# A three-layer decoder block on one core: residual loads begun when the projection is done, a second late batch, an earlier silu, bfloat16 marks and one more expert pair

## The edit

- ScalarE at k = 6 does conv_silu(6, 7) ahead of high. TensorE does turn_x(2) and turn_x(3) ahead of round 7 instead of after it.
- The four loads of x2 are issued by ScalarE, ahead of row 15, after the projection's last round and the stores of batches 0 to 13. Batches 14 and 15 are stored to a buffer of their own, `x1_late`, and loaded from there: batch 14 by ScalarE after row 15, batch 15 by SP.
- The marks are made by VectorE alone, for eight q in one instruction, in bfloat16. A token's number is split into a high and a low part (`height`, `within`), which fill two tables side by side, 144 columns of a bfloat16 product. POOL works out the tiles' experts meanwhile; `more` is worked out after the marks. The identity matrix for `experts` is made in `route`.
- The first two gathers and weights take their numbers straight from the table. The loop runs one pair further, over two tiles that hold only dummies, in place of the steps after the loop. TensorE reads a tile's expert number a step sooner.

```diff
@@ mamba, ScalarE
             def row(n, u, ssm, ahead, load):
                 m, v = n + 1, 1 - u
+                if not ahead:
+                    act.wait_ge(filled, 16 * LATE)
+                    act.wait_ge(stored, 16 * (BATCH - LATE))
+                    act.wait_ge(proj, ROUNDS * BATCH)
+                    rows = io["x1"].rearrange("(h j) b d -> (j b) h d", j=GROUP)
+                    for a in range(0, NG, AT_ONCE):
+                        act.dma_start(keep["x2"][:, a:a + AT_ONCE, :], rows[:, a:a + AT_ONCE, :]).then_inc(keep["x1_most"][TT * a // NG], 16)
...
+                    if ahead and k == 6:
+                        conv_silu(m, v, 6, 7)
                     if ssm:
                         high(n, k)
...
                         if k == 6:
-                            conv_silu(m, v, 6, 7)
                             z_silu(m, 6)
...
             each_row(nc.scalar, row)
+            for t in range(TT):
+                act.wait_ge(stored, 16 * (BATCH - 1))
+                act.wait_ge(keep["x1_most"][t], 16 * NG // TT // AT_ONCE)
+                late_rows(act, 0, t)
@@ mamba, SP
+            def late_home(n):
+                late = isinstance(n, int) and n >= BATCH - LATE
+                return io["x1_late"][n - BATCH + LATE] if late else io["x1"][:, n, :]
...
-            sp.wait_ge(proj, ROUNDS * BATCH)
             sp.wait_ge(keep["padded"], 64)
-            rows = io["x1"].rearrange("(h j) b d -> (j b) h d", j=GROUP)
-            sp.wait_ge(filled, 16)
-            for a in range(0, NG, AT_ONCE):
-                sp.dma_start(keep["x2"][:, a:a + AT_ONCE, :], rows[:, a:a + AT_ONCE, :]).then_inc(keep["x1_most"][TT * a // NG], 16)
             for u in range(2):
                 load_ke(sp, io, keep, u, u)
                 load_toep(sp, io, keep, u, u)
...
                 hold(sp, keep["last_stored"][t], 16, sp_held)
-                sp.dma_start(keep["x2"][BATCH - 1::BATCH, hs, :],
-                             io["x1"].rearrange("(h j) b d -> j h b d", j=GROUP)[:, hs, BATCH - 1, :]).then_inc(keep["x1_last"][t], 16)
+                sp.wait_ge(keep["x1_most"][t], 16 * NG // TT // AT_ONCE)
+                late_rows(sp, 1, t)
@@ mamba, TensorE
+                        if k == 7:
+                            turn_x(m, v, 2)
+                            turn_x(m, v, 3)
                         round_of(m, k)
                         if k == 5:
                             turn_x(m, v, 0)
                             turn_x(m, v, 1)
-                        if k == 7:
-                            turn_x(m, v, 2)
-                            turn_x(m, v, 3)
@@ route, TensorE and VectorE
+                g, u, i = q // AT_ONCE, q // AT_ONCE % DEEP, q % AT_ONCE
+                if i == 0:
+                    pe.wait_ge(marked_at, MARKS * (g + 1))
+                nc.tensor.matmul(table[:, 0:2 * TILES], is_place[:, u, i, :], worth[:, u, i, :, :].rearrange("p w t -> p (w t)"),
+                                 start=q == 0, stop=q == TOPK * NG - 1).then_inc(table_mm, 1)
...
+            for g in range(BATCHES):
+                u = g % DEEP
+                wait_for(dve, table_mm, AT_ONCE * (g - DEEP + 1))
+                nc.vector.tensor_tensor(is_tile[:, u, :, :], *against(number_b[:], tile_b[:], g, TILES), ALU.is_equal).then_inc(marked_at, 1)
+                nc.vector.tensor_tensor(is_place[:, u, :, :], *against(number_b[:], place_b[:], g, P), ALU.is_equal).then_inc(marked_at, 1)
+                dve.wait_ge(marked_at, MARKS * g + 1)
+                _, high = against(number_b[:], height_b[:], g, TILES)
+                nc.vector.tensor_tensor(worth[:, u, :, 0, :], is_tile[:, u, :, :], high, ALU.mult).then_inc(marked_at, 1)
+                nc.vector.tensor_scalar(worth[:, u, :, 1, :], is_tile[:, u, :, :], within[:, 0:1], None, ALU.mult).then_inc(marked_at, 1)
@@ experts, POOL
-            for it in range(2):
-                for u in range(2):
-                    gather(2 * it + u, u, it)
-                    if it:
-                        weigh(u, u, 0)
+            for t in range(2):
+                gather_first(t)
+            for t in range(2):
+                weigh_first(t)
+                gather(2 + t, t, 1)
...
-            with nc.gpsimd.Fori(3, TILES // 2 + 1) as it:
-                with nc.gpsimd.If(it < more + 2):
+            with nc.gpsimd.Fori(3, TILES // 2 + 2) as it:
+                with nc.gpsimd.If(it < more + 3):
...
-            for u in range(2):
-                add(2 * more + u, u)
@@ experts, TensorE
             def body(t, u, it, first, last):
+                e = number(t)
                 turn(t + 1, 1 - u, it + u)
-                e = number(t)
...
-            each_used_pair(nc.tensor, more, TILES // 2, body)
-            turn_act(2 * more + 1, 1)
-            down(2 * more + 1, 1)
+            each_used_pair(nc.tensor, more + 1, TILES // 2 + 1, body)
```

166 lines of the change are left out of this document (88 added, 78 removed).

## What the kernel has to compute

```python
x = x + mamba(layernorm(x))             # projection to z, x, B, C, dt; 4-tap conv; scan; gate; rmsnorm; projection
x = x + long_conv(ctx, ctx, layernorm(x))   # 64 heads of 8: kv products, causal convolution of length 512 along features
x = x + experts(layernorm(x))           # 12 choices, top 2 of softmax + bias; 8 are gated MLPs, 4 are the identity
```

## Where the time went without the edit

| | |
|---|---|
| runs | 1737.26, 1739.52, 1743.07 us (median 1739.52) |
| profiled execution | 1741.13 us, its span 1739.4 us |
| granted clock, mean | 0.945 |
| mamba | 0 to 906 us |
| long_conv | 907 to 1397 us |
| route | 1397 to 1459.5 us |
| experts | 1459.7 to 1739.4 us |
| busy | PE 89%, DVE 67%, ACT 52%, POOL 52% |

### One profiled run, no edit

How to read it: one execution, slowest core, us unless ns; L and a number is a source line. 1 busy time by engine, 2 the same in 40 slices (tenths; PEclk the granted TensorE clock), 3 DMA queues, 4 the chain that set the end, 5 groups by cost and what they waited for, 6 DMA issues and landing times. The chain is left out here.

```text
span 1739.4 us, 30429 instructions
## 1 busy us (share of the span) xinstructions
PE 1540.7 (89%) x8720; PEld 1122.9 (65%) x8721; DVE 1159.1 (67%) x2319; ACT 898.4 (52%) x2052; POOL 911.9 (52%) x1093
## 2 busy tenths in 40 slices
PE   5889999999999999999947988999998838999984
PEld 5778888888888888788834555666555636444431
DVE  5778877778877788777747899988887573000000
ACT  4766677666777666776724533445333350322221
POOL 0244444444344444444446888878776216566653
PEclk9899999999999999999979999999999755999997
DMA  5222222322212222122281122222333184444442
GB/s 193 86 100 100 94 73 85 110 99 99 92 58 98 100 99 93 58 97 99 88 273 39 46 53 60 64 64 70 91 106 95 61 260 173 67 79 78 74 78 44
DMA packets 106057, 164.99 MB, mean 95 GB/s; under 512 B 30512, under 2 KB 57168, under 8 KB 105936
## 3 DMA queue, kind: packets, MB, share of 16 engines
q1 hardware_dynamic: 91952, 135.76, 24.1%
q0 software_dynamic: 9376, 19.55, 6.5%
q10 hardware_dynamic: 4608, 8.39, 1.3%
HBM read 126.96 MB, written 36.26 MB: 94 GB/s over the span
## 5 line engine op out<-in xcount | busy, mean ns | idle before, releaser
L1441 PE MATMUL conv_whole<-kv,toep 128*128 128x512 f32 x640 | 353.6, 635 | 43.8 <-DVE prods L1327 24.8
L879 PE MATMUL ring<-xn_hi,win_hi 128*128 128x256 f32 x1088 | 323.3, 297 | 4.5 <-DVE xn_lo L652 4.3
L879 PE MATMUL ring<-xn_hi,win_lo 128*128 128x256 f32 x1088 | 310.3, 285 | 0.0
L879 PE MATMUL ring<-xn_lo,win_hi 128*128 128x256 f32 x1088 | 309.5, 284 | 0.0
L412 POOL TENSOR_TENSOR yz<-ysum,zs 128x256 f32<-128x256 f32 x128 | 105.2, 822 | 328.7 <-DVE ysum L759 326.4
L665 DVE SCALAR_TENSOR_TENSOR xc<-xraw,convw,xc 128x256 f32<-128x256 f32 x384 | 232.2, 669 | 0.0
L1443 PEld LDWEIGHTS conv_half<-kv,toep 128*128 128x128 f32 x640 | 124.8, 195 | 159.6 <-issue 159.6
L879 PEld LDWEIGHTS ring<-xn_hi,win_hi 128*128 128x128 f32 x1088 | 208.5, 192 | 26.3 <-issue 15.8
L879 PEld LDWEIGHTS ring<-xn_lo,win_hi 128*128 128x128 f32 x1088 | 208.8, 192 | 0.6
L879 PEld LDWEIGHTS ring<-xn_hi,win_lo 128*128 128x128 f32 x1088 | 209.1, 192 | 0.0
L531 ACT ACTIVATE mix<-mix,cum_neg 128x256 f32<-128x256 f32 (+1 forms) x512 | 183.8, 442 | 1.7 <-POOL mix L436 1.4
(11 more groups left out here) (260 smaller groups left out, 3320.6 us busy)
## 6 DMA issues: line engine op xcount, KB each, us to landing
mix<-sums SPq DMA_DIRECT2D x64, 768.0 KB, 5.7
xt<-in_x SPq DMA_DIRECT2D x16, 512.0 KB, 3.6
xr<-in_x SPq DMA_DIRECT2D x16, 512.0 KB, 3.6
x<-x SPq DMA_DIRECT2D x4, 2048.0 KB, 17.8
ke<-in_ctx SPq DMA_DIRECT2D x32, 256.0 KB, 4.0
toep<-padded SPq DMA_DIRECT2D x32, 256.0 KB, 3.8
xn<-xn_b ACTq DMA_DIRECT2D x32, 256.0 KB, 2.0
out<-x SPq DMA_DIRECT2D x32, 256.0 KB, 3.6
```

The source lines that it names most:

```text
L879: mm = nc.tensor.matmul(out, l[a], r[b], start=i == 0, stop=i == len(pairs) - 1)
L1441: nc.tensor.matmul(yw[lb][:], toep[:, u, (lb - mb) * P:(lb - mb + 1) * P], kv[:, u, mb, 0:WB], start=mb == 0, stop=mb == lb)
```

## On the chip

The edit saved 1.3% of the run time.

The changed kernel took 1718.23 us in the median of four runs (1714.77 to 1719.63), beside 1741.3 for four runs of the kernel before (1737.26 to 1745.73): a ratio of 0.9869, 95% interval 0.9846 to 0.9892, or 23 us less. The forecast was 1721, 18.6 us less than its median of 1739.52. The profiled execution has a span of 1717.9 us, 21.5 less than before.

A forecast was written before the change was run, and what follows sets the result against it. TensorE bounds the first block's rows, the marks chain the route stage, POOL's tile the expert loop. Terms -8.1 + 1.5 - 9 - 3 + 0 = -18.6 from the median of 1739.52 gave 1721, range 1711 to 1734.

The forecast's parts named there:

- Rows: In the first block's rows, the silu ahead of high and turn_x ahead of round 7 win 8.1 us.
- the 2.2 us a row at turn_x: In the first block's rows, TensorE's wait at turn_x if the silu stayed behind high: 2.2 us in each row.
- 13 x 0.62: In the first block, 13 rows each shortened by the 0.62 us of the silu pair: 8.1 us.
- Loads: Between first and second block, x2 loads issued from ScalarE's queue hold it but land sooner: +1.5 us.
- quieter half: Second block's first statistics, put at 909.8 to 914.2; the forecast took 911.7, from the quieter half.
- they cost what the whole late load would, nothing while finish is last: End of first block: the second late buffer and extra filler copy lie in idle queue time, costing nothing.
- Marks: Route stage: eight bfloat16 batches of 2.85 us, 22.8 against 31.18, and the stage ends 9.4 sooner, entered as -9.
- Rival (d): Marks at two elements a cycle, capped at -10 by SP, or whole turn stall gone, -14: 1714, chance 0.08.
- Head of the experts: At the experts' start, identity made earlier and gathers reading numbers straight from the table: -3 us, at most 3.4.
- without memset, select and copies the first goes about 1460.2: POOL at the experts' head: first gather about 1460.2 instead of 1462.10, the second 1.24 later, 1461.4: -3.0 us.
- the sign: At the experts' head, the second gather goes out about 2 us after the barrier in place of 5.
- The extra pair: End of expert loop: one more pair, then 7.5 us of empty passes and a 0 to 9 closing: 0 us.

## Afterwards

### Why the prediction was right, and where its steps were off

**Rows, right in size; the path is shown in part.** The silu fitted into ScalarE's idle time and 0.62 us came off the way to scale_x; the thirteen rows became 8.1 us shorter (7.6 against the kernel with both edits undone), as reckoned, the wait fell by 9.1, and the late one was still scale_x (1.17 us in the row shown). Undoing turn_x changed nothing and undoing the silu gave all of it back; the 2.2 us a row at turn_x, which the forecast had for that case, came to 27.0 / 15 = 1.8. That a row's time hangs on the turn's wait, as the sum of 13 x 0.62 takes for granted, was not borne out in the changed kernel: with scale_x moved ahead that wait is gone, and an undisturbed row is as long as with it (53.76 and 51.54). In the kernel before no run tests it. So the path is confirmed only as far as scale_x, and that the whole row followed it by nearly 0.62 us was partly luck.

**Loads, near in sum, wrong in two terms.** ScalarE was held, 10.0 us of its arithmetic, high slipped by 869.22 - (871.60 - 9.78) = 7.4 us and not 9.3, and finish by 6.4. In the other direction, 8.9 us passed from the end of finish (891.54) to the statistics (900.43), where the "quieter half" had 7.5. So 2.9 too much and 1.4 too little make +0.05 out of +1.5. The step "they cost what the whole late load would, nothing while finish is last" stands in the changed kernel as far as its queue shows; with the loads back on SP it would have been wrong by about 3 us.

**Marks, right.** Priced from float32 rows at 1.05 ns an element, the tensor_tensors should take 0.76, 1.23 and 0.76; they took 0.76, 1.22 and 0.75. The Trainium skill (VectorE: DVE Perf Modes, "What auto-detection actually checks") had these three at one element a cycle for the operand with step 0, and the trace agrees: (1.22 - 0.75) / (1024 - 576) is 1.05 ns an element, as in float32. The tensor_scalar took 0.36, between the 0.45 from the rows and the 0.30 estimated from the page. The 0.45 had a slip of its own: (0.29 - 0.15) / 256 is 0.55 ns and not 0.52, and the earlier trace rows also has 0.29 for 128 elements, so these rows give no sound price for an element. With the two casts the term is -9.5, and the sum was -9.4 before it was rounded to -9: the batches took 22.0 instead of 22.8, and the tail 2.7 instead of 2.5. Rival (d)'s faster marks were not there, and its cap was.

**Head of the experts, wrong in size.** The step "without memset, select and copies the first goes about 1460.2" failed: -0.8 and not -3. The 0.95 us of idleness after the copy in the earlier trace rows was read as the copy's price. After the change there is no copy, and 2.15 us still pass. Half of that is POOL's own load of the number of pairs, 1.1 us when it was moved, which in the kernel before had run beside the select (from 1460.1 and 1460.09). The chain above has the pieces: POOL is let go 0.2 us after the write, the load takes 0.79 and its register steps 0.3, and then come 0.85 us ahead of the gather, which stay when the load is moved (0.75) and were there behind the copy (0.90): they look like the indirect transfer's own preparation and not the copy's price. The rest of the miss is 0.3 between the two gathers (1.50 us apart, not 1.24) and 0.4 until the second one's rows are turned; the second gather goes out 3.65 us after the write, where about 2 was the sign.

The Trainium skill (DMA: Bandwidth & Descriptors, "Latency and other measured facts") gives about 600 ns as the floor of a `tensor_load`. The traces go below it: POOL's load of this number took 0.79 us here, but 0.51 in the kernel before.

**The extra pair, right at about nothing.** -1.3 for the loop and end. The tile's 0.04 us in 36 tiles makes 1.4 of it, so TensorE's or POOL's new order in the loop was worth that little, which the forecast had as nothing; which of the edits did it wasn't tried. The empty passes and the closing took 11.65 us after the loop, in the forecast's range of 7.5 plus 0 to 9, and the cut loops show that the passes, not the last add's landing, are the end.

Against the forecast the profile lies at -1.7 us in the rows, -1.4 in the loads, -0.5 in the marks, +2.2 in the head and -1.5 in the loop and the end, -2.9 in all. The miss in the head is hidden by the others, so the total is better than its terms, and that is luck.

### What to carry to other kernels

A wait that a profile names is the last of several: before moving the instruction that it waits for, read the whole run of the engine behind it, since here some 20 us of waiting moved from scale_x to xn_lo to z_silu. Judge such an edit by the time from one row to the next and not by the wait: moving scale_x took the named wait away and left the row as long as it was, while work taken out of ScalarE's run and casts put earlier in it each made the row shorter. A step that disappears uncovers what ran beside it (the load of a number beside memset and select), so list that too. And in a loop of fixed length over a part that varies, the empty passes stand at the end of the kernel, in no engine's busy time; here a second condition around the rest took 8.5 us off.

### What the runs showed of the hardware

The second block, the same in all these kernels, took 490 to 501 us from first query to `marked`. The busy time of each engine in that stretch, with the granted clock (third number from the end), in the kernel with half of the marks and in the one with the loads shared out:

```profile
904.83:1394.99 490.16, 436.79 (x1911) 276.11 (x1909) 398.84 (x623) 200.21 (x456) 346.88 (x327) 0.94 0.26 73
```

The second:

```profile
907.99:1409.39 501.40, 446.50 (x1908) 281.44 (x1908) 398.75 (x624) 200.36 (x456) 347.17 (x327) 0.92 0.25 71
```

VectorE, ScalarE and POOL are busy equally long to 0.3 us. TensorE is busy for 9.7 us more at 0.92 instead of 0.94, and that is most of the 11.2 us. This stretch alone scatters by more than several of the parts of the change, which is why the parts were read from their stretches.

ScalarE issued two loads of 2 MB in about 1 us and was then held by the third and fourth, 5.63 and 5.87 us in the changed kernel; with two loads on each engine neither was held (1.25 us on ScalarE, 1.02 on SP). Whether the number of loads or their bytes set this, no run shows. ScalarE's issue starts while earlier arithmetic of its own still runs: the first at 856.44, the arithmetic until 859.2.
